# Reordering the instruction queues behind the attention: layer norms behind Gelus, feed-forward pieces in the drain, kept reads before the last stores

## The diff under test

The same instructions are issued, with the same tiles; their order in the five queues behind the attention differs, and one wait of `expert_hidden` is relaxed by one copy. In the drain the pieces of blocks 0 and 1 start earlier, and the last sequence's layer norm stands ahead of most of their Gelus. In the expert phase expert pieces swap places with pieces of the fallback layer on PE, `copy_inputs` and `expert_bias` with `ff_residual` and `add_fb2` on DVE, and `normalise` stands behind more Gelus on ACT. At the end `ff_out(13)` stands behind the last expert, `hidden(15)` before `ff_out(14)`, and the kept reads before the last three stores.

```diff
 SP
-            for m in range(9):
+            for m in range(6):
                 load_x1(m + 2)
                 store_out(m)
+            load_x1(8)
+            load_x1(9)
+            store_out(6)
+            load_x1(10)
             load_w1(2)
+            store_out(7)
+            load_w2(2)
             load_x1(11)
-            load_w2(2)
-            store_out(9)
...
             load_x1(14)
+            store_out(11)
+            load_x1(15)
             store_out(12)
-            load_x1(15)
-            store_out(13)
-            store_out(14)
-            sp.wait_ge(out_sb, STEPS * 4)
-            store_out(15)
 
             for i in range(2):
                 sp.wait_ge(ye_dma[i], 16 * PAIR_GROUPS * (PAIRS // 2))
             for n, (first, end) in enumerate(COMBINED):
                 for k in range(TOP_K):
                     sp.dma_start(y_kept[k][:, first:end, :], y_places[k][:, first:end, :]).then_inc(y_kept_dma[n], 16)
+            store_out(13)
+            store_out(14)
+            store_out(15)
 PE, the drain (in the step function)
                 each(q, 4, scores, 11)
+                if q[3] is None and q[4] is not None:
+                    hidden(0, 0)
...
                 each(q, 2, masks, 8, 9)
+                if q[3] is None and q[4] is not None:
+                    hidden(0, 1)
                 each(q, 4, transpose_o)
                 if q[3] is None and q[4] is not None:
-                    hidden(0, 0)
+                    hidden(0, 2)
...
                 each(q, 4, transpose_y)
                 if q[3] is None and q[4] is not None:
-                    hidden(0, 1)
+                    hidden(0, 3)
...
                 if q[4] is None and q[5] is not None:
-                    hidden(0, 2, 3)
-                    hidden(1, 0)
+                    hidden(1, 0, 1, 2)
                 each(q, 5, transpose_x1)
                 if q[4] is None and q[5] is not None:
-                    hidden(1, 1)
+                    hidden(1, 3)
 PE, the experts
-                pe.wait_ge(xgT_sb, e + 1 if e % 2 else e + 2)
+                pe.wait_ge(xgT_sb, e + 1)
...
-            hidden(1, 2, 3)
             ff_out(0, 0, 1, 2, 3)
...
             ff_out(9, 2, 3)
+
+            expert_hidden(0)
             transpose_inputs(1)
             hidden(11, 0, 1)
-
-            expert_hidden(0)
-            hidden(11, 2, 3)
             expert_out(0)
             expert_hidden(1)
-            ff_out(10, 0, 1)
+            hidden(11, 2, 3)
             expert_out(1)
             transpose_inputs(2)
+            ff_out(10, 0, 1)
+            transpose_inputs(3)
             ff_out(10, 2, 3)
-            transpose_inputs(3)
-            hidden(12, 0, 1, 2, 3)
...
             expert_hidden(6)
-            ff_out(13, 0, 1)
+            hidden(14, 0, 1)
             expert_out(6)
             expert_hidden(7)
-            ff_out(13, 2, 3)
+            hidden(14, 2, 3)
             expert_out(7)
+            ff_out(13, 0, 1, 2, 3)
+            hidden(15, 0, 1, 2, 3)
             ff_out(14, 0, 1, 2, 3)
-            hidden(15, 0, 1, 2, 3)
             ff_out(15, 0, 1, 2, 3)
 ACT, the drain (in the step function)
                 each(q, 0, copy_x)
                 if q[4] is None and q[5] is not None:
-                    gelu(0, 2, 3)
+                    gelu(1, 0)
                 each(q, 4, exps, 11)
+                if q[3] is None and q[4] is not None:
+                    gelu(0, 0)
                 each(q, 5, layer_norm, 0)
...
                 each(q, 3, exps, 6, 7, 8)
+                if q[4] is None and q[5] is not None:
+                    gelu(1, 1, 2)
                 each(q, 5, copy_x1)
                 if q[3] is None and q[4] is not None:
-                    gelu(0, 0, 1)
+                    gelu(0, 2, 3)
 ACT, the end
-            expert_gelu(5)
-            gelu(14, 0, 1, 2, 3)
-            expert_gelu(6)
             normalise(11)
+            expert_gelu(7)
+            gelu(14, 2, 3)
+            gelu(15, 0, 1, 2, 3)
             normalise(12)
-            expert_gelu(7)
             normalise(13)
-            gelu(15, 0, 1, 2, 3)
             normalise(14)
             normalise(15)
 DVE
             ff_residual(7)
-            ff_residual(8)
...
             copy_inputs(0)
+            ff_residual(8)
             copy_inputs(1)
+            expert_bias(0)
             ff_residual(9)
-            add_fb2(10)
-            expert_bias(0)
-            add_fb2(11)
             expert_bias(1)
             copy_inputs(2)
             copy_inputs(3)
+            add_fb2(10)
             ff_residual(10)
-            add_fb2(12)
             expert_bias(2)
             expert_bias(3)
             copy_inputs(4)
+            copy_inputs(5)
+            add_fb2(11)
             ff_residual(11)
-            copy_inputs(5)
...
+            expert_bias(6)
+            add_fb2(13)
+            expert_bias(7)
             add_fb2(14)
-            expert_bias(6)
-            expert_bias(7)
             ff_residual(13)
+            ff_residual(14)
             add_fb2(15)
-            ff_residual(14)
             ff_residual(15)
 POOL
+            add_fb2(8)
             read_kept(0, 4)
             deviations(6)
             read_inputs(0)
-            add_fb2(8)
+            add_fb2(9)
             deviations(7)
             read_inputs(1)
-            add_fb2(9)
             deviations(8)
             read_kept(4, 7)
+            write_outputs(0)
             deviations(9)
-            write_outputs(0)
             write_outputs(1)
```

More of the change, by code:

```diff
@@ L615, in _ @@
                 load_w2(e)
-            for m in range(9):
+            for m in range(6):
                 load_x1(m + 2)
                 store_out(m)
+            load_x1(8)
+            load_x1(9)
+            store_out(6)
+            load_x1(10)
             load_w1(2)
+            store_out(7)
+            load_w2(2)
             load_x1(11)
-            load_w2(2)
-            store_out(9)
             load_w1(3)
             load_w2(3)
+            store_out(8)
             load_x1(12)
@@ L627, in _ @@
             load_w2(4)
-            store_out(10)
+            store_out(9)
             load_w1(5)
@@ L631, in _ @@
             load_x1(13)
-            store_out(11)
             load_w1(6)
             load_w2(6)
+            store_out(10)
             load_w1(7)
@@ L999, in _ @@
             ff_out(9, 2, 3)
+            expert_hidden(0)
             transpose_inputs(1)
             hidden(11, 0, 1)
-            expert_hidden(0)
-            hidden(11, 2, 3)
             expert_out(0)
             expert_hidden(1)
-            ff_out(10, 0, 1)
+            hidden(11, 2, 3)
             expert_out(1)
             transpose_inputs(2)
+            ff_out(10, 0, 1)
+            transpose_inputs(3)
             ff_out(10, 2, 3)
-            transpose_inputs(3)
-            hidden(12, 0, 1, 2, 3)
             expert_hidden(2)
-            ff_out(11, 0, 1)
+            hidden(12, 0, 1)
             expert_out(2)
             expert_hidden(3)
-            ff_out(11, 2, 3)
+            hidden(12, 2, 3)
             expert_out(3)
             transpose_inputs(4)
+            ff_out(11, 0, 1)
+            transpose_inputs(5)
+            ff_out(11, 2, 3)
+            expert_hidden(4)
             hidden(13, 0, 1)
[L1022 to L1026, removed]
             expert_out(4)
             expert_hidden(5)
-            ff_out(12, 2, 3)
+            hidden(13, 2, 3)
             expert_out(5)
             transpose_inputs(6)
+            ff_out(12, 0, 1)
+            transpose_inputs(7)
+            ff_out(12, 2, 3)
+            expert_hidden(6)
             hidden(14, 0, 1)
-            transpose_inputs(7)
-            hidden(14, 2, 3)
-            expert_hidden(6)
-            ff_out(13, 0, 1)
             expert_out(6)
             expert_hidden(7)
-            ff_out(13, 2, 3)
+            hidden(14, 2, 3)
             expert_out(7)
+            ff_out(13, 0, 1, 2, 3)
+            hidden(15, 0, 1, 2, 3)
             ff_out(14, 0, 1, 2, 3)
-            hidden(15, 0, 1, 2, 3)
             ff_out(15, 0, 1, 2, 3)
@@ L1124, in step @@
                 each(q, 4, copy_o)
+                if q[3] is None and q[4] is not None:
+                    gelu(0, 1)
                 each(q, 0, middle_part)
@@ L1153, in expert_gelu @@
                                    bias=b1[:, e, c:c + 1]).then_inc(eg_sb, 1)
-            gelu(1, 0, 1, 2, 3)
+            gelu(1, 3)
             act.wait_ge(rel_sb, 2)
@@ L1158, in _ @@
             gelu(2, 0, 1, 2, 3)
-            gelu(3, 0)
+            gelu(3, 0, 1)
             normalise(0)
-            gelu(3, 1, 2, 3)
+            gelu(3, 2, 3)
             gelu(4, 0, 1)
@@ L1168, in _ @@
             gelu(6, 2, 3)
-            gelu(7, 0, 1)
             normalise(3)
-            gelu(7, 2, 3)
-            gelu(8, 0, 1)
+            gelu(7, 0, 1, 2, 3)
             normalise(4)
-            gelu(8, 2, 3)
```

(46 more changed lines are left out.)

## What the kernel has to compute

```python
x = layernorm(x + attention(x))      # 16 heads of 8, rotary, causal
x = layernorm(x + ffn(x))

def ffn(x):                          # 8192 tokens, 8 experts, top 2
    scores, experts = top_k(softmax(xf @ Wr), 2)
    scores = scores / scores.sum(-1)
    y_fb = gelu(xf @ fw1 + fb1) @ fw2 + fb2          # the fallback layer, 128 -> 512 -> 128
    fb_mask, y = False, 0
    for e in range(8):
        eligible = (experts == e).any(-1) & ~fb_mask
        rank = cumsum(eligible) - 1
        keep = eligible & (rank < 320)               # capacity 320 for each expert
        overflow = eligible & ~keep
        fb_mask |= overflow                          # overflowed once: fallback, no later expert
        y = where(overflow, y_fb, y)
        idx = the kept tokens
        h = gelu(xf[idx] @ W1[e] + b1[e])
        y[idx] += (h @ W2[e] + b2[e]) * w_e[idx]
    return y
```

## Baseline

| | before |
|---|---|
| time, median of 3 runs | 746.03 us (745.15 to 746.57) |
| the profiled execution's own time | 745.28 us |
| its span in the trace | 743.6 us |
| PE busy | 618.3 us (83%) |
| DVE busy | 499.1 us (67%) |
| ACT busy | 398.7 us (54%) |
| POOL busy | 386.6 us (52%) |
| PE busy in 600 to 610 us and in 620 to 630 us | 5.90 and 6.70 us |
| PE busy in 640 to 690 us | 48.79 of 50 us |
| PE busy in 690 to 710 us | 9.69 of 20 us |
| PE busy from 710 us on | 0 |

### One profiled run, no edit

One profiled execution on the slowest core, in us unless ns is written; L12 is line 12 of the kernel. 1 busy time (PEld: TensorE's weight loads), 2 busy tenths in 40 slices (PEclk: granted clock), 3 DMA queues, 4 the chain that ended last, 5 costly groups with the idle time before them and its releaser, 6 DMA issues.

```text
span 743.6 us, 20946 instructions
## 1 busy us (share of the span) xinstructions
PE 618.3 (83%) x6874; PEld 405.1 (54%) x6874; DVE 499.1 (67%) x1349; ACT 398.7 (54%) x837; POOL 386.6 (52%) x680
## 2 busy tenths in 40 slices
PE   1177999999999999999999999868987968999600
PEld 0034666666666666666666665535654745777400
DVE  7265787888888888888888886367897832122342
ACT  0104666767777677777777776735434342444300
POOL 7003455656566565665655656531245584663334
PEclk9988999999999999999999999979999999999955
DMA  2333343332423333233333331003112132541130
GB/s 62 81 108 96 104 125 82 86 87 76 100 73 85 84 77 95 71 82 87 76 90 77 86 80 30 17 9 107 46 40 57 47 89 79 153 118 61 53 94 25
DMA packets 95639, 57.53 MB, mean 77 GB/s; under 512 B 20438, under 2 KB 86311, under 8 KB 95568
## 3 DMA queue, kind: packets, MB, share of 16 engines
q1 hardware_dynamic: 93672, 53.14, 27.6%
q0 software_dynamic: 1920, 3.79, 1.7%
HBM read 32.04 MB, written 25.07 MB: 77 GB/s over the span
## 4 chain that ended last, share of the span: by engine, by line
PE 57%; DVE 13%; SPq 10%; issue 5%; DMA 5%; ACT 4%; POOL 4%; DVEq 0%; ACTq 0%; POOLq 0%
PE bank L741 11%; PE bank L705 8%; PE bank L756 8%; SPq L536 4%; PE bank L810 4%; PE bank L876 3%; PE bank L760 3%; PE bank L943 3%; SPq L521 3%; PE bank L786 2%; DMA stacked_parts<-parts 2%; PE bank L801 2%; PE bank L928 2%; PE bank L718 2%; PE bank L773 2%
## 5 line engine op out<-in xcount | busy, mean ns | idle before, releaser
L1837 POOL TENSOR_SCALAR_AFFINE_SELECT probs<-probs 128x256 f32<-128x256 f32 (+1 forms) x384 | 189.7, 499 | 179.9 <-ACT probs L1054 169.0
L1054 ACT ACTIVATE probs<-bank 128x512 f32<-128x512 f32 x384 | 215.4, 597 | 58.1 <-PE bank L741 57.9
L1311 DVE TENSOR_REDUCE row_max<-bank 128x2 f32<-128x512 f32 (+8 forms) x384 | 192.6, 550 | 40.1 <-PE bank L718 38.1
L741 PE MATMUL bank<-q_ring,KM 128*128 128x256 bf16 (+1 forms) x1024 | 143.7, 250 | 11.8 <-DMA q_ring<-shift_out 6.7
L741 PEld LDWEIGHTS bank<-q_ring,KM 128*128 128x128 bf16 x1024 | 70.1, 98 | 72.8 <-issue 33.4
L705 PE MATMUL bank<-KM,q_ring 128*32 128x512 bf16 (+6 forms) x1536 | 95.6, 336 | 12.3 <-DMA KM<-stacked_parts 7.1
L1067 ACT ACTIVATE KM<-bank,fb 128x512 f32<-128x512 f32 x64 | 42.9, 684 | 82.5 <-PE bank L810 81.5
L756 PE MATMUL bank<-probs,V 128*32 128x256 f32 x1024 | 81.7, 392 | 3.0 <-POOL probs L1837 3.0
L810 PE MATMUL bank<-x1T_all,fw 128*128 128x512 f32 x128 | 70.4, 677 | 8.3 <-ACT KM L1067 8.3
L876 PEld LDWEIGHTS bank<-fw,KM 128*128 128x128 f32 x512 | 61.7, 196 | 6.4 <-issue 5.1
L876 PE MATMUL bank<-fw,KM 128*128 128x128 f32 x512 | 63.3, 280 | 0.9 <-ACT KM L1067 0.9
(11 more groups left out here) (184 smaller groups left out, 1000.6 us busy)
## 6 DMA issues: line engine op xcount, KB each, us to landing
stacked_parts<-parts SPq DMA_DIRECT2D x128, 64.0 KB, 2.1
KM<-stacked_parts SPq DMA_DIRECT2D x128, 48.0 KB
q_ring<-stacked_parts SPq DMA_DIRECT2D x96, 48.0 KB
x_in<-in_L_attn_x SPq DMA_DIRECT2D x32, 128.0 KB, 2.2
stacked_parts<-parts SPq DMA_DIRECT2D x32, 128.0 KB, 2.0
x_rows<-x SPq DMA_DIRECT2D x32, 128.0 KB, 1.9
x_in<-x_rows SPq DMA_DIRECT2D x16, 256.0 KB, 3.0
w<-in_L_ffn_W SPq DMA_DIRECT2D x16, 256.0 KB, 4.0
```

What stands on the lines that cost most here:

```text
L741: mm = pe.matmul(score_ps[i % 2][:, h * width:(h + 1) * width], KM[b.mod][:, first + h, j, kb * P:(kb + 1) * P], QS[b.mod][:, j, kb * P:T] ...
L1054: act.activation(probs[:, i, :], score_ps[i % 2][:, :], ACT.Exp, scale=SCALE).then_inc(p_sb, 1)
L1311: reduced = dve.tensor_reduce(row_max[:, s, g0:g0 + count], max_ring[u % 2][:, at:at + count * keys].rearrange("p (g k) -> p g k", k=keys) ...
L1837: pool.affine_select(out=diag, in_=diag, pattern=[[0, heads], [1, P]], compare_op=ALU.is_ge, fill=0.0, base=0, channel_multiplier=-1).then ...
```

## Measured

The edit saved 4.0% of the run time.

The kernel after takes 716.25 us (median of 4 runs, 714.83 to 717.19), the kernel before beside it 745.65 us (745.15 to 746.57). The ratio is 0.9603 with a 95% interval of 0.9583 to 0.9623: 29.4 us faster, about twice the forecast.

What follows compares the result with a forecast made beforehand. Three stretches of the chain act one after the other, and a gain in each should reach the end: 3 + 6 + 5 = 14 us off 746 gives 732 us, between 724 and 741; faster by over 0.2% had 0.9.

Steps and rivals of the forecast that it cites:

- the three places: Three stretches of the chain, one after the other: routing on DVE 3 us, experts 6 us, end 5 us.
- The drain: Before the routing, DVE idles 5.75 us for the last logits; layer norm ahead of most Gelus gains 3 us.
- The routing: DVE from 507 to 570 us, called busy almost without a break; the only gain counted was 3 us before it.
- The experts: PE idles 3.03 and 3.30 us for input copies; copies first, with smaller waits of expert 0, gain 6 us.
- From 640 us on PE is nearly full and gives nothing: Late stretch of PE's work, after the waits for copies: no gain counted.
- The end: hidden(15) waits 4.03 us for a Gelu, kept rows combine late behind the last store; gain 5 us.
- the 8 or more: At the end, the us suggested by the Gelu wait and the late combining; only 5 us of it counted.
- a serial chain of deviations and layer norms: At the end, blocks 12 to 15 behind gelu(15), about 4 us each; a reason to count only 5 us.
- The way to end slower: Last 8 blocks: late layer norms hold POOL, DVE's residuals and copies, 1 us or so each; some 753 us; slower 0.06.

## Looking back

### Why the prediction was wrong

The prediction had the direction and the three places right, and half the size: 14 us forecast, 29.4 measured. The main cause of the measured gain is that instructions which wait no longer stand ahead of ones that others want: in the queues of DVE, ACT and POOL from the routing to the last expert, and in those of PE and SP behind it. The new order of routing and experts alone makes the kernel 15.0 us faster (731.74 us against 746.78); with the new tail on top of it (the second matrix product of block 13, ff_out(13), moved behind the last expert, and the reads of the experts' outputs moved ahead of the last stores) it is another 12.6 us faster (719.17); and the drain adds some 2 us.

- **The drain, 3 us forecast for DVE's wait for the last logits: right in size.** That wait fell from 5.75 us to 2.35 us, as the last sequence's layer norm stands ahead of most Gelus on ACT. About 2 us of the 3.4 reach the end: with the drain's order alone the ratio was 0.9966 (0.994 to 0.9992), and the whole change without it has 0.9633 where the whole change has 0.9603. About 1 us is lost inside the routing. In the trace with the drain's order alone PE then stands idle 2.93 us for the routing (1.33 before), its next two pieces of `hidden` take 3.60 us at a granted clock of 0.54 in place of 1.96 us at 1.00, and DVE waits 0.96 us for a matmul of the routing behind them, where it did not wait before.
- **The routing, no gain forecast because DVE is "busy almost without a break" from 507 to 570 us: wrong.** A queue that is 89% busy from the last logits to the lists of slots had one wait of 3.4 us in it, from 569.2 to 572.6 us, just where the stretch named by the prediction ends. It is for a layer norm of block 4 that ACT held behind two Gelus of block 8. With ACT's new order the wait is gone and the routing takes 81.1 us in place of 85.1; with the new order of the experts but ACT's old one the wait is there and it takes 86.4. A share of busy time does not show such a wait; the view of what DVE waited for does.
- **The experts, 6 us forecast for the copies and some smaller waits: right mechanism, undersized.** From the lists of slots to the last expert the new order of routing and experts saves 10.4 us (95.9 to 85.5). With DVE's new order alone, PE's 6.3 us of waits for copies fell away, and this stretch was 9.0 us shorter. One term left out was the clock: the same 454 matmuls took 79.99 us with the waits (granted clock 0.96 over the stretch) and 76.37 us without them (1.00), and right behind the first wait two pieces of `hidden` took 3.05 us at 0.62 in place of 1.88. The Trainium skill, "TensorE: Matmul & The Clock Gate", section "What's actually happening", says of the array's clock that "the default state is throttled, and activity releases the throttle"; the trace agrees, as the 0.62 behind the wait and the 3.62 us between the two sums show. The other was idle time: with all orders of the change PE is idle 1.3 us between the first transpose of gathered inputs and the last expert, in place of 9.6, which is 8.3 us less. There the clock gives back only some 1.4 us, because the wait for the first gather (3.2 us) has matmuls at a granted clock of 0.50 behind it.
- **"From 640 us on PE is nearly full and gives nothing": wrong, and with the end the largest miss.** A full stretch can still be relieved of work that need not be there. ff_out(13), 3.74 us, moved from between the last experts to behind them, where PE had been idle 4.9 of 17.4 us and ran part of the rest at a lower clock.
- **The end, 5 us forecast out of "the 8 or more" of two waits: undersized.** The two waits in the rows were 4.03 us (PE for a Gelu) and 7.37 us (the combining for its reads), 11.4 us together, and both are gone. PE ran from the last expert to its last matmul in 14.4 us in place of 15.6 to 19.5 in five traces with the old tail, though it had ff_out(13) to do as well, and the combining began 7.3 to 7.4 us sooner behind that. I had taken off 3 us for a serial chain of deviations and layer norms that ends in the last store. It is there, 3.3 to 4.0 us a block, but costs only 2.1 us, as most of it runs beside `ff_out` and the combining.
- **The way to end slower**, late layer norms that hold POOL and DVE at each block, did not come to pass in the whole change. A form of it did when the order was cut in two: with the experts' order but ACT's old order of blocks 3 to 9, POOL stood 12.65 us before an addition whose load waited behind a store and a layer norm, PE waited 7.5 us for gathered inputs, and the kernel was 4.4 to 5.7 us faster in place of 15.0.

The parts do not add up when each is put on the kernel before: drain, experts (without ACT's part) and tail alone gave 13.4 us of 29.4 by their medians. The tail alone left PE waiting 10.0 us for copies where it had waited 6.5. Put on top of one another, the orders of routing and experts give 15.0 us, the tail 12.6, and what is left for the drain is about 2.

What stays open: ACT's order of blocks 3 to 9 was not run alone, nor were PE's new tail and the earlier reads run apart, so that only rows of the traces tell their shares. The drain's share is not known to better than some 2 us. And why each trace has the logits at another time (504.11 to 508.19 us in the six kernels with the old drain) was not traced further.

### What to carry to other kernels

Where every engine works off a handwritten queue, look for the instruction that waits long while something behind it in its queue is wanted elsewhere (here an addition and a residual in front of a copy, a Gelu in front of a layer norm, a store in front of a read), and put it last; the view of waits finds it even in an engine that is 89% busy. Count a wait of TensorE at more than its length where the matmuls behind it run at the lower clock, and ask of a full stretch which of its work could stand in an idle one later. Orders of several queues are one design: a part can lose most of its worth without an order that it leans on (4.4 to 5.7 us in place of 15.0 here), so try it together with that.

### What the runs showed of the hardware

The same wait does not always bring the lower clock. In two kernels with the old order behind the last expert PE waited 3.62 us for the same Gelu; then the last two pieces of hidden(15), four matmuls, took 1.98 us and ff_out(15) 3.81 us in the one, with a granted clock of 1.00 from the last expert to PE's last matmul, and 3.78 and 5.92 us in the other (0.74). The 3.78 are 1.9 times the 1.98, close to the ratio of the clock's two levels, 2.4 and 1.2 GHz. From the last expert to the end of the span the old order took 54.3 to 58.4 us in five traces, the new one, in which PE does not wait, 48.0 to 48.6 in three. The Trainium skill's page on TensorE, "TensorE: Matmul & The Clock Gate", section "What's actually happening", calls the slow start of the array run-variable; these two traces, of two kernels with the same order there, agree. So an order without waits of PE made the kernel not only faster but steadier at its end.

That engines take their queues strictly in order shows in the kernel with the experts' order but ACT's old one: POOL stood 12.65 us before an addition, until 588.42 us, and issued the reads of kept rows behind it only from 589.88 us on, though their list was there from 580.80 us. The Trainium skill, "Perfetto Trace Analysis", section "Tensor Engine Instruction (MATMUL, LD_WEIGHTS)", says so of ACT, DVE and GpSimd and names PE's early weight loads as the one exception; the trace agrees for POOL.
